# Attention with a projection on eight cores: where the maxima's products stand in a round of four tiles

**Profile.** How to read it: one execution, slowest core, us unless ns; L and a number is a source line. 1 busy time by engine, 2 the same in 40 slices (tenths; PEclk the granted TensorE clock), 3 DMA queues, 4 the chain that set the end, 5 groups by cost and what they waited for, 6 DMA issues and landing times.

```text
span 432.8 us, 10775 instructions; the slowest of 8 cores (430.7 to 432.8 us)
## 1 busy us (share of the span) xinstructions
PE 408.7 (94%) x3368; PEld 254.3 (59%) x3368; DVE 332.6 (77%) x570; ACT 313.7 (72%) x619; POOL 127.3 (29%) x124
## 2 busy tenths in 40 slices
PE   8999899998999999999999999999999999989995
PEld 7654556664665565656655666566565565555664
DVE  5959889987877888788878887788878887844555
ACT  4866688787876777767766777577676776678883
POOL 5523745410444332122221231223211222124220
PEclk9999999999999999999999999999999999989999
DMA  7701020000000020002000200011000200020021
GB/s 189 246 17 38 3 73 30 14 0 16 2 2 1 14 76 2 2 0 87 2 2 2 69 18 2 2 32 57 1 2 2 87 2 0 2 75 2 15 61 36
DMA packets 11217, 13.87 MB, mean 32 GB/s; under 512 B 3961, under 2 KB 5977, under 8 KB 11165
## 3 DMA queue, kind: packets, MB, share of 16 engines
q1 hardware_dynamic: 10977, 13.01, 10.7%
q10 hardware_dynamic: 188, 0.19, 0.2%
HBM read 7.81 MB, written 3.15 MB: 25 GB/s over the span
## 4 chain that ended last, share of the span: by engine, by line
PE 72%; DVE 14%; issue 7%; ACT 3%; DMA 3%; SPq 1%; DVEq 0%; ACTq 0%
PE acc_bank L814 25%; PE m_bank L667 12%; PE s_bank L766 8%; PE s_bank L768 8%; PE s_bank L779 7%; DVE part_max L1163 7%; DVE p_lo L1278 5%; PE y_bank L768 2%; PE y_bank L766 2%; DMA x_stage<-x_parts 2%; PE s_bank L757 1%; PE s_bank L801 1%; PE s_bank L758 1%; ACT s_bank L1070 1%; DVE x_part_max L1191 1%
## 5 line engine op out<-in xcount | busy, mean ns | idle before, releaser
L1163 DVE TENSOR_REDUCE part_max<-m_bank 128x1 f32<-128x512 f32 x256 | 171.2, 684 | 59.9 <-PE m_bank L667 59.2
L1062 ACT ACTIVATE p_hi<-s_bank 128x512 f16<-128x512 f32 x200 | 119.0, 595 | 94.1 <-PE s_bank L779 82.4
L814 PE MATMUL acc_bank<-v_ops,p_hi 128*128 128x193 f16 x1024 | 158.4, 247 | 0.1
L814 PE MATMUL acc_bank<-v_ops,p_lo 128*128 128x97 f16 x1024 | 149.8, 208 | 0.0
L1278 DVE TENSOR_TENSOR p_lo<-s_bank,p_hi 128x512 f16<-128x512 f32 x192 | 127.3, 683 | 23.8 <-ACT s_bank L1070 23.7
L560 POOL TENSOR_TENSOR p_lo<-x_stage,p_hi 128x512 f16<-128x512 f32 x63 | 72.7, 1155 | 234.3 <-ACT x_stage L1070 190.3
L814 PEld LDWEIGHTS acc_bank<-v_ops,p_lo 128*128 128x128 f16 x1024 | 98.1, 98 | 29.2 <-issue 21.8
L1070 ACT ACTIVATE s_bank<-s_bank 128x512 f32<-128x512 f32 x192 | 115.1, 600 | 0.0
L814 PEld LDWEIGHTS acc_bank<-v_ops,p_hi 128*128 128x128 f16 x1024 | 100.4, 98 | 23.3 <-issue 3.9
L667 PE MATMUL m_bank<-q_hi,k_hi 96*128 96x512 f16 x256 | 97.3, 381 | 12.3 <-DVE part_max L1163 12.1
L766 PE MATMUL s_bank<-k_hi,q_lo 128*128 128x512 f16 x168 | 63.9, 381 | 1.9 <-DMA k_lo<-max_rows 1.6
(11 more groups left out here) (183 smaller groups left out, 380.6 us busy)
## 6 DMA issues: line engine op xcount, KB each, us to landing
x_stage<-x_parts SPq DMA_DIRECT2D x16, 256.0 KB, 7.2
x_stage<-x SPq DMA_DIRECT2D x8, 384.0 KB, 3.7
y<-x_stage SPq DMA_DIRECT2D x14, 192.0 KB, 2.5
v_all<-q_hi SPq DMA_DIRECT2D x4, 136.0 KB
v_all<-k_hi SPq DMA_DIRECT2D x14, 34.0 KB
y<-x_stage SPq DMA_DIRECT2D x4, 96.0 KB, 1.8
q_lo<-q_hi SPq DMA_DIRECT2D x2, 128.0 KB
q_hi<-q_hi SPq DMA_DIRECT2D x2, 120.0 KB
```

The source lines that it names most:

```text
L814: last = nc.tensor.matmul(acc_bank[s // 2][:, a:a + width], parts[:, g % P_RING, k], v_ops[:, t, 0:width], start=(starts and s % 2 == 0 an ...
L1062: nc.scalar.activation(p_hi[:, g % P_RING, :], s, ACT.Exp, bias=P_SHIFT, scale=exp_scale)
L1163: nc.vector.tensor_reduce(part_max[:, kt, qb:qb + 1], m_of("max", number)[:, :], axis=AX.X, op=ALU.max).then_inc(max_taken, 1)
```

**Old kernel.**

| | before |
|---|---|
| time, median of 3 runs | 433.86 us (433.74 to 434.35) |
| profiled execution | 434.4 us, span 432.8 us on the slowest core (430.7 to 432.8) |
| TensorE (PE) busy | 408.7 us, 94% |
| PE weight loads (PEld) busy | 254.3 us, 59% |
| VectorE (DVE) busy | 332.6 us, 77% |
| ScalarE (ACT) busy | 313.7 us, 72% |
| GpSimd (POOL) busy | 127.3 us, 29% |
| chain that ended last | PE 72%, DVE 14%, issue 7%, ACT 3%, DMA 3% |
| granted TensorE clock, per core | 0.994 to 1.000 |

**Task.**

```python
t = einsum('bchw,oc->bohw', x, Wt) + bt          # Wt: 288 x 192
Q, V, K = t[:, :96], t[:, 96:192], t[:, 192:]    # each 96 x 4096
score = einsum('bcq,bck->bqk', Q, K) / 96 ** 0.5
index = softmax(score, axis=1)                   # over the queries q
out = einsum('bcq,bqk->bck', V, index)           # 96 x 4096
out = einsum('bchw,oc->bohw', out, Wd) + bd
return out + x
```

**Modification.** TensorE's and VectorE's order within a round changes; no instruction is added or taken out, and the order in which the two banks are used stays. With M a maxima product, S2 and S3 the two 128-row products that finish the third and fourth tile, and V0 to V3 the sums of the four tiles before, a round on TensorE, after its 34-row products, was V0 M0 S2 S3 V1 M1 V2 M2 V3 (turn or projection) M3 and becomes M0 V0 S2 M1 S3 V1 M2 V2 (turn or projection) M3 V3. On VectorE, with m a maximum and l a low half, m0 l0 l1 m1 l2 m2 m3 becomes m0 l0 m1 l1 m2 l2 m3; `acc_to_sbuf` moves to the end of the first round. The first of these rounds, with two sums due, has an order of its own.

```diff
--- before.py
+++ after.py
@@ -933,6 +933,10 @@
                     for g in (g0, g0 + 1):
                         wait_later_s_free(pe, g)
                         full_scores(g, s_of(g)[:, :], 0, CHUNK, True, False)
+                        if len(sums) < FOUR and g == g0:
+
+                            add_pv(sums[0])
+                            max_product(*due[0])
                     wait_later_s_free(pe, g0 + 2)
                     if ends:
                         pe.wait_ge(max_taken, MAXES * CHUNKS)
@@ -947,24 +951,35 @@
                             third_scores(g0 + 3, 1 - n, end_s_bank[a][:, 0:HALF], a * HALF, (a + 1) * HALF, True, False)
                     else:
                         third_scores(g0 + 3, 1, s_of(g0 + 3)[:, :], 0, CHUNK, True, False)
-                    for n in range(FOUR):
-                        for g in sums[n:n + 1]:
-                            add_pv(g)
-                        for of, i in due[n:n + 1][:FOUR - 1 - n]:
+
+                    if len(sums) == FOUR:
+                        for of, i in due[0:1]:
                             max_product(of, i)
-                        if n == 0:
-                            if ends:
-                                for a in END_ORDER:
-                                    full_scores(g0 + 3, end_s_bank[a][:, 0:HALF], a * HALF, (a + 1) * HALF, False, True)
-                            full_scores(g0 + 2, s_of(g0 + 2)[:, :], 0, CHUNK, False, True)
-                            if not ends:
-                                full_scores(g0 + 3, s_of(g0 + 3)[:, :], 0, CHUNK, False, True)
+                        add_pv(sums[0])
+                    if ends:
+                        for a in END_ORDER:
+                            full_scores(g0 + 3, end_s_bank[a][:, 0:HALF], a * HALF, (a + 1) * HALF, False, True)
+                    full_scores(g0 + 2, s_of(g0 + 2)[:, :], 0, CHUNK, False, True)
+                    for of, i in due[1:2]:
+                        max_product(of, i)
+                    if len(sums) < FOUR:
+                        add_pv(sums[1])
+                        max_product(*due[2])
+                    if not ends:
+                        full_scores(g0 + 3, s_of(g0 + 3)[:, :], 0, CHUNK, False, True)
+                    if len(sums) == FOUR:
+                        add_pv(sums[1])
+                        for of, i in due[2:3]:
+                            max_product(of, i)
+                        add_pv(sums[2])
                     if b == TURN_FOUR:
                         turn_att(p - FIRST)
                     if b in PROJECT_FOURS:
                         project(p - FIRST, PROJECT_FOURS.index(b))
-                    for of, i in due[FOUR - 1:]:
+                    for of, i in due[3:]:
                         max_product(of, i)
+                    if len(sums) == FOUR:
+                        add_pv(sums[3])
             for g in range(TILES - FOUR, TILES - 1):
                 add_pv(g)
             add_last_pv()
@@ -1339,24 +1354,24 @@
                     for of, n in due[0:1]:
                         take_max(of, n)
                     lo_exponentials(g0)
+                    for of, n in due[1:2]:
+                        take_max(of, n)
                     lo_exponentials(g0 + 1)
                     if b == (2 if p == FIRST else 1):
                         invert(p - FIRST)
-                    for of, n in due[1:2]:
+                    for of, n in due[2:3]:
                         take_max(of, n)
                     lo_exponentials(g0 + 2)
-                    if b == 0:
-                        acc_to_sbuf(p - 1)
+                    if b in PROJECT_FOURS:
+                        add_x(p - FIRST, PROJECT_FOURS.index(b))
+                    for of, n in due[3:]:
+                        take_max(of, n)
                     if g0 + FOUR == TILES:
                         last_lo_exponentials()
                     elif g0 + 3 not in POOL_LO:
                         lo_exponentials(g0 + 3)
-                    for of, n in due[2:3]:
-                        take_max(of, n)
-                    if b in PROJECT_FOURS:
-                        add_x(p - FIRST, PROJECT_FOURS.index(b))
-                    for of, n in due[3:]:
-                        take_max(of, n)
+                    if b == 0:
+                        acc_to_sbuf(p - 1)
                     if b == TURN_FOUR:
                         turned_att_lo(p - FIRST)
                     if b == FOURS - 2 and p < LAST_PASS:
```

**Outcome.** Run time went down by 2.8%.

| | before | after |
|---|---|---|
| time, median | 433.86 us (433.74 to 434.35) | 421.85 us (421.74 to 422.16) |
| ratio | 1 | 0.9722 (95% interval 0.9705 to 0.9739) |
| profiled execution: slowest span | 432.8 us | 420.5 us |
| TensorE busy | 408.7 us, 94% | 402.3 us, 96% |
| VectorE busy | 332.6 us | 333.6 us |

The kernel is 12.0 us faster. VectorE does the same work in the same busy time; TensorE waits less for it. In the kernel after, `take_max` is L1178 and `lo_exponentials` L1293; TensorE's helpers keep their lines.

A forecast was written before the change was run, and what follows sets the result against it. TensorE was taken to bound the rounds of four, waiting for an unread maxima bank. Gains of 9.6 us (waits) and 2.0 us (other rounds), 11.6 us at most, less 1 us, gave 423.3 us, range 420.8 to 428.5.

The forecast's parts named there:

- Waits before the fourth product: TensorE, 18 turn and projection rounds: removing the fourth maximum's wait saves 0.45 us per projection, about 0.7 per turn, 9.6 us.
- Plain rounds: TensorE, the other 29 rounds: the fourth maximum takes 0.22 instead of 0.29 us, 0.07 us each, 2.0 us in all.
- the 1 us that the forecast had taken off: Deducted for sums waiting on the accumulator copy, now last in its round, and the changed handover behind the 34-row products.
- The way to a slower kernel: Third low half frees its score bank late; next 34-row products wait 0.3 us in 47 rounds: about 437 us, slower 0.06.

**Why the prediction was right, and where its terms were off.**

**The cause.** The main cause of the 12.0 us is that, before, VectorE read the third maximum behind the third low half, and TensorE's fourth product stood waiting in the rounds that turn or project: there the turn or projection takes one use of the two-bank ring, so the fourth product needs the bank of the third maximum and not of the second. In these 18 rounds, a round took 6.55 us before and 6.05 us after: 9.3 of the 12.0 us, of which 7.4 us lie at the fourth product. With only that maximum and that low half exchanged on VectorE, and TensorE left alone, the kernel took 427.72 us instead of 434.02, these rounds fell to 5.95 and 6.13 us, and TensorE's waits for a maxima bank fell from 8.4 to 1.3 us, none of it left in these rounds.

**Waits before the fourth product, forecast at 9.6 us, measured 9.3 us.** The profile of before listed 8.4 us in 20 waits; 18 of them, 7.1 us, stand before the fourth product of these rounds, and the other two, 1.3 us, at 77 and 107 us, were counted with them. The forecast took the spacing of the starts in place of the idle time, since a product of 0.38 us lets the next one start after 0.22 us. For the projection rounds the number was right (0.45 us forecast, 0.50 measured), but in part by luck. The fourth product's start moved from 0.68 to 0.28 us behind the projection's last product, which gives 0.40 us. Another 0.13 us came from a wait that the forecast did not have: the projection's own first product waited for the second maximum. It started 0.58 us after the sum ahead of it before, and 0.45 us after it in the changed kernel (218.71 to 219.16 us). VectorE's second maximum and TensorE's rows before:

```profile
222.71 0.68 DVE L1163 TENSOR_REDUCE part_max<-m_bank 128x1 f32<-128x512 f32 x1
...
222.96 0.21 PE L814 MATMUL acc_bank<-v_ops,p_lo 128*128 128x97 f16 x1
223.54 0.44 PE L858 MATMUL m_bank<-att_hi,wd_hi 97*96 97x512 f32 x1
```

For the turn the forecast was too much (0.7 against 0.5 us, of which 0.08 us are again the turn's own product): there the third maximum is still read just too late. The timeline of the changed kernel, VectorE's third maximum and then TensorE's fourth product:

```profile
257.84 0.68 DVE L1178 TENSOR_REDUCE part_max<-m_bank 128x1 f32<-128x512 f32 x1
...
258.66 0.38 PE L667 MATMUL m_bank<-q_hi,k_hi 96*128 96x512 f16 x1 [0.15 <-DVE part_max L1178]
```

The product starts 0.14 us after the maximum's end at 258.52 us. In the changed kernel with only the last sum put ahead of the fourth product, so that it fills this wait, the turn round took 5.74 us; in the kernel before with only the third maximum and the third low half exchanged on VectorE it took 5.95 us, 0.60 us less than before.

**Plain rounds, forecast at 0.07 us each in 29 rounds, 2.0 us in all.** An ordinary plain round fell from 5.35 to 5.29 us, so the size per round was right. The stretch with the accumulator copy did not gain (5.42 and 5.43 us): it is 0.14 us longer than the others, 0.8 us in six passes, which is most of the 1 us that the forecast had taken off for it. The plain stretches gave 1.1 us together, without the boundaries.

**The step that was missing: the pass boundaries.** Five of them fell from 5.57 to 5.29 us, 1.4 us in all, and the forecast had counted them as plain rounds with 0.07 us. In the kernel before, the next pass's first product came 0.45 us after the fourth maximum's product, where a plain round has 0.21 us (TensorE's timeline before):

```profile
242.03 0.38 PE L667 MATMUL m_bank<-q_hi,k_hi 96*128 96x512 f16 x1
242.48 0.38 PE L766 MATMUL s_bank<-k_hi,q_lo 128*128 128x512 f16 x1
```

The source has extra waits there (new keys, packed rows, the maxima's row). A reading that fits is that, before, the fourth product was itself held up until just then, so the sequencer got to those waits with nothing queued ahead. The runs go with it. Before, the product started 0.14 us after VectorE had read the second maximum (241.89 to 242.03 us), so it was held; with only the third maximum and the third low half exchanged it still was, and all five boundaries kept the 0.44 to 0.45 us. With VectorE's new order and TensorE's old one it was not held, and the step was 0.31 us; in the changed kernel with the last sum ahead of the fourth product it was not held either, and the step was 0.22 us at three of five boundaries, so it is not the order at the boundary that gave the gain. What the 0.09 us between these two are stays open, and how the sequencer comes into it is argued and not shown.

These terms explain the distance of the forecast, 423.3 us, from the 421.85 us measured. The change gave 1.4 us more than forecast: 1.0 us more at the five boundaries, 0.4 us more in the other plain rounds with the accumulator copy, 0.3 us less in the turn and projection rounds and 0.2 us less at the sixth boundary. The other 0.4 us lie outside these rounds and were not followed.

**The way to a slower kernel that the forecast named was real, in the parts.** It was that the last low half, now behind three maxima, frees its score bank too late for the next round's 34-row products. With VectorE's new order and TensorE's old one this happened, in the plain rounds: 15.8 us in 29 such waits (the forecast's picture was 0.3 us in each of 47 rounds), and 446.45 us. In the full change it did not, because the first product stands right behind the 34-row ones, so VectorE starts its alternation one sum, 0.51 us, earlier, and the next two products come early enough for it. With only the first product put back behind the first sum the kernel took 437.69 us. And TensorE's new order with VectorE's old one took 454.99 us, as the fourth product then ran into a second maximum not yet read. Neither engine's new order is worth anything alone (plus 21.0 and plus 12.4 us), though the one exchange on VectorE, a part of its new order, gave half of the gain; together they are worth minus 12.0 us. Only the fourth product's own place comes out even: with it behind the last sum the kernel took 422.19 us, as the turn rounds gained 2.0 us and two pass boundaries lost 2.1 to 2.7 us to a late transfer.

The Trainium skill, Perfetto Trace Analysis, section Optimization Strategy, advises to find the gaps on the engine that limits and to make the dependencies that end them start sooner, and says that a gap that repeats can mean too few buffers. This case agrees with the first part, with 8.4 us of gaps turned into 2.0; the buffers stayed two, and it was the order in which they were filled and read that closed the gap. Whether a third buffer would have done it was not tried.

**What to carry to other kernels.**

When two engines hand buffers back and forth in a ring, an order on one of them is only good or bad against the other's: write both down as one schedule, with the time at which each buffer is made, read and needed, and change both together. A round in which the limiting engine does something extra needs a look of its own, since its reuse distances differ from a plain round's; one exchange there gave half of the gain here. Size a wait by the distance of two starts, against the same distance where nothing waits, and not by the idle time that the profile prints, and look also at what the waiting engine does right behind it, where a second, unlisted delay can go with the first.

**What the runs showed of the hardware.**

TensorE started a product 0.14 us after the VectorE instruction that released its bank had ended (258.52 to 258.66 us), but the 34-row products started 0.25 to 0.33 us after the end of the low half that released theirs (256.96 to 257.21 and 251.10 to 251.43 us). In the 29 waits for a low half under VectorE's order alone the difference, 0.19 us, comes to 5.5 us, an estimate from these rows; it may be a part of why that run, expected at 432 to 435 us, took 446.45 us. Going from the 34-row products to a 96-row maximum cost about as much as going to a 128-row sum: 0.31 us between starts in both (249.24 to 249.55 us after, 254.43 to 254.74 us before), so the new neighbour of the 34-row products had next to no price.
